# Attention steps of one key block for two heads, with the keys' low parts in two matmuls of 64 rows

**Profiler page.** One profiled execution on the slowest core, in us unless ns is written; L12 is line 12 of the kernel. 1 busy time (PEld: TensorE's weight loads), 2 busy tenths in 40 slices (PEclk: granted clock), 3 DMA queues, 4 the chain that ended last, 5 costly groups with the idle time before them and its releaser, 6 DMA issues.

```text
span 3037.3 us, 86161 instructions
## 1 busy us (share of the span) xinstructions
PE 2855.0 (94%) x38213; PEld 2010.3 (66%) x38277; DVE 2066.7 (68%) x2883; ACT 1904.1 (63%) x2363; POOL 1019.2 (34%) x662
## 2 busy tenths in 40 slices
PE   4999999989989989999999999999989999999996
PEld 3666667666656665767676666677666667666674
DVE  6878788889867663333333333348879999898975
ACT  5666666766655655556555656557666667676764
POOL 2333333322767520000000000015555566555544
PEclk8999999999999999999999999999999999999997
DMA  3122222101423111211212211110111111111101
GB/s 105 57 95 77 92 81 90 51 28 40 139 91 108 50 38 43 71 65 65 86 50 79 72 65 63 50 36 23 35 52 49 45 52 46 45 40 47 37 23 45
DMA packets 111014, 184.13 MB, mean 61 GB/s; under 512 B 12648, under 2 KB 78128, under 8 KB 110640
## 3 DMA queue, kind: packets, MB, share of 16 engines
q1 hardware_dynamic: 98352, 145.04, 14.6%
q0 software_dynamic: 12288, 33.57, 3.3%
HBM read 92.58 MB, written 85.98 MB: 59 GB/s over the span
## 4 chain that ended last, share of the span: by engine, by line
PE 76%; DVE 10%; issue 6%; ACT 5%; POOL 2%; DMA 1%; SPq 0%; another core or an unknown queue 0%; DVEq 0%; ACTq 0%; POOLq 0%
PE pair L580 22%; PE bank L655 14%; PE pair L641 13%; PE bank L602 6%; PE bank L610 6%; PE bank L600 6%; DVE arena L1146 4%; ACT arena L801 3%; PE bank L564 2%; PE bank L523 2%; PE bank L625 1%; POOL w_lo L1251 1%; PE bank L552 1%; PE bank L535 1%; DVE q_n L1069 1%
## 5 line engine op out<-in xcount | busy, mean ns | idle before, releaser
L1146 DVE TENSOR_TENSOR arena<-arena 128x1024 bf16<-128x1024 f32 x854 | 1120.6, 1324 | 290.9 <-ACT arena L801 264.7
L801 ACT ACTIVATE arena<-pair 128x1024 f32<-128x1024 f32 x1024 | 1038.5, 1022 | 420.8 <-PE pair L580 387.3
L580 PE MATMUL pair<-qT,kT 128*128 128x512 f16 x4096 | 1066.1, 383 | 50.7 <-ACT arena L801 48.1
L1264 POOL TENSOR_TENSOR arena<-arena 128x1024 bf16<-128x1024 f32 x170 | 352.3, 2073 | 1382.3 <-ACT arena L801 1376.9
L600 PEld LDWEIGHTS bank<-vhl,arena 128*128 128x128 bf16 x8192 | 592.2, 99 | 132.1 <-issue 14.4
L602 PE MATMUL bank<-vhl,arena 128*128 128x64 bf16 x8192 | 656.6, 195 | 9.3 <-issue 9.3
L600 PE MATMUL bank<-vhl,arena 128*128 128x65 bf16 x8192 | 654.4, 193 | 9.4 <-issue 9.4
L602 PEld LDWEIGHTS bank<-vhl,arena 128*128 128x128 bf16 x8192 | 553.6, 98 | 132.9 <-issue 14.8
L580 PEld LDWEIGHTS pair<-qT,kT 128*128 128x128 f16 x4096 | 341.7, 98 | 313.5 <-ACT arena L801 56.5
L610 PE MATMUL bank<-vhl,arena 128*128 128x65 bf16 x8192 | 422.1, 194 | 16.7 <-issue 9.2
L817 ACT ACTIVATE h_f<-pair,b1T 128x512 f32<-128x512 f32 x320 | 219.3, 685 | 334.1 <-PE pair L641 334.0
(11 more groups left out here) (191 smaller groups left out, 2391.6 us busy)
## 6 DMA issues: line engine op xcount, KB each, us to landing
routed_rows<-h_f SPq DMA_DIRECT2D x80, 256.0 KB, 3.8
att<-routed_rows SPq DMA_DIRECT2D x40, 512.0 KB, 4.4
expert_rows<-att SPq DMA_DIRECT2D x40, 512.0 KB, 2.9
raw<-in_L_ffn_w SPq DMA_DIRECT2D x32, 512.0 KB
xn_rows<-s_hl SPq DMA_DIRECT2D x16, 512.0 KB, 3.0
xT_out<-xn_rows SPq DMA_DIRECT2D x64, 128.0 KB
w_lo<-in_L_attn_x SPq DMA_DIRECT2D x64, 128.0 KB
out<-w_lo SPq DMA_DIRECT2D x64, 128.0 KB
```

The costliest lines, as they stand in the source:

```text
L580: t = nc.tensor.matmul(pairs[n % 2][:, i * BANK:(i + 1) * BANK], kT[b % 2][:, part, kb * P:(kb + 1) * P], qT[g % 2][:, h, :], start=(part ...
L801: nc.scalar.activation(p_f32[:, n % NP, :], pairs[n % 2][:, :], ACT.Exp).then_inc(exped, 1)
L1146: nc.vector.tensor_tensor(p_lo[:, n % NP, :], p_f32[:, n % NP, :], p_top[:, n % NP, :, 1], ALU.subtract).then_inc(lowed, 1)
L1264: nc.gpsimd.tensor_tensor(p_lo[:, n % NP, :], p_f32[:, n % NP, :], p_top[:, n % NP, :, 1], ALU.subtract).then_inc(lowed_pool, 1)
```

**Old kernel.**

| | before |
|---|---|
| median of 3 runs | 3035.11 us (3035.08 to 3036.11) |
| profiled execution, its own time | 3039.06 us |
| its span | 3037.3 us |
| TensorE matmuls busy | 2855.0 us (94%) |
| VectorE busy | 2066.7 us (68%) |
| ScalarE busy | 1904.1 us (63%) |
| GpSimd busy | 1019.2 us (34%) |
| mean granted TensorE clock, share of full speed | 0.979 |
| chain that ended last | TensorE 76%, VectorE 10%, issue 6%, ScalarE 5% |

**Reference program.**

```python
xn = layer_norm(x, norm_g)
q, kv = xn @ Wq, xn @ Wkv                  # 8 heads of 64; one head of keys and values
k, v = kv[..., :dh], kv[..., dh:]
q, k = l2norm(q * SCALE), l2norm(k)        # SCALE = 16
q, k = q * sqrt(SCALE), k * sqrt(SCALE)
sim = einsum('bhid,bjd->bhij', q, k)
out = einsum('bhij,bjd->bhid', softmax(sim), v)
s = layer_norm(out.reshape(b, n, h * dh) @ Wout, out_norm_g)
x = x + s * silu(mixture_of_experts(xn))
```

**Modification.** A step is now one key block for two neighbouring heads. The two heads meet the keys' high parts in one matmul of 128 rows each; the keys' low parts meet the queries' high parts alone, in a matmul of 64 rows for each head, the first in rows 0 to 63 and the second in rows 64 to 127. The product of the two low parts is left out. For that, the queries of odd heads are stored with the low part first. Two heads are accumulated at a time, so the accumulators of the weighed values take three banks instead of two, and the side chains have one bank instead of two. The weighing matmuls are in order of heads, and the wait for the low parts stands ahead of all of them. Some side chains have other slots, and the reciprocals of the sums have two buffers.

```diff
-    NPAIR = KB // 2
-    STEPS = H * NPAIR
+    STEPS = H // 2 * KB
...
-    S_AT = [3 * g for g in range(BG)] + [base[0] + 24 * (g - BG) + 12 for g in range(BG, NG)]
+    S_AT = [3 * g for g in range(BG)] + [base[0] + 24 * (g - BG) + 3 for g in range(BG, NG)]
...
-            O_AT.append(base[g + 1] + 16 * j + 9)
+            O_AT.append(base[g + 1] + 16 * j + 10)
...
-        acc_banks = banks[0:2]
+        acc_banks = banks[0:3]
-        side_banks = [b[:, :] for b in banks[2:4]]
+        side_banks = [banks[3][:, :]]
...
-        qhl = sb("qhl", [P, H, 2, DH], F16)
+        qhl = sb("qhl", [P, H // 2, 4, DH], F16)
+        q_his, q_los = qhl[:, :, 0:4:3, :], qhl[:, :, 1:3, :]
...
             def scores(n):
-                g, h, pr, _ = step(n)
+                g, h, kb = step(n)
...
+                pair, K, Q, keys = pairs[n % 2], kT[b % 2], qT[g % 2], slice(kb * P, (kb + 1) * P)
                 for i in range(2):
-                    kb = 2 * pr + i
-                    for part in range(2):
-                        t = nc.tensor.matmul(pairs[n % 2][:, i * BANK:(i + 1) * BANK],
-                                             kT[b % 2][:, part, kb * P:(kb + 1) * P], qT[g % 2][:, h, :],
-                                             start=(part == 0), stop=(part == 1))
+                    nc.tensor.matmul(pair[:, i * BANK:(i + 1) * BANK], K[:, 0, keys], Q[:, h + i, :],
+                                     start=True, stop=False)
+
+                for i in range(2):
+                    rows = slice(i * DH, (i + 1) * DH)
+                    t = nc.tensor.matmul(pair[:, i * BANK:(i + 1) * BANK], K[rows, 1, keys], Q[rows, h + i, :],
+                                         start=False, stop=True)
                 t.then_inc(scored, 1)
...
             def weigh(n):
...
+                pe.wait_ge(*low_done(n))
...
-                if pr == 0:
-                    pe.wait_ge(divided, hh - 1)
                 for i in range(2):
-                    kb = 2 * pr + i
+                    hh = g * H + h + i
+                    bank = acc_banks[hh % 3]
+                    if kb == 0:
+                        pe.wait_ge(divided, hh - 2)
                     for qb in range(GT):
...
-                pe.wait_ge(*low_done(n))
-                for i in range(2):
-                    kb = 2 * pr + i
                     for qb in range(GT):
```

More of the change, by code:

```diff
@@ L182, in step @@
     def step(n):
-        hh, pr = divmod(n, NPAIR)
-        g, h = divmod(hh, H)
-        return g, h, pr, hh
+        g, rest = divmod(n, STEPS)
+        return g, 2 * (rest // KB), rest % KB
     with ExitStack() as ctx:
@@ L256, in build_program @@
         att = [sb(f"att{i}", [P, GT, H, DH], F32) for i in range(2)]
-        oden = sb("oden", [P, GT, 1], F32)
+        oden = [sb(f"oden{i}", [P, GT, 1], F32) for i in range(2)]
         o_rest = sb("o_rest", [P, INNER], BF16)
@@ L335, in build_program @@
                              "q_hi", "q_lo", "q_turned", "qT_copied")]
-        scored, exped, lowed, lowed_pool, weighed = [sem(n) for n in (
-            "scored", "exped", "lowed", "lowed_pool", "weighed")]
+        scored, exped, lowed, lowed_pool, first_weighed, weighed = [sem(n) for n in (
+            "scored", "exped", "lowed", "lowed_pool", "first_weighed", "weighed")]
         head_inv, divided = sem("head_inv"), sem("divided")
@@ L535, in prepare_q @@
                     t = nc.tensor.transpose(view[:, h * P:(h + 1) * P],
-                                            qhl[:, h, :, :].rearrange("p a b -> p (a b)"), ident16[:, :])
+                                            qhl[:, h // 2, 2 * (h % 2):2 * (h % 2) + 2, :].rearrange(
+                                                "p a b -> p (a b)"), ident16[:, :])
                 t.then_inc(q_turned, 1)
@@ L569, in scores @@
             def scores(n):
-                g, h, pr, _ = step(n)
+                g, h, kb = step(n)
                 b = g // BG
                 pe.wait_ge(qT_copied, GT * (g + 1))
-                pe.wait_ge(kT_copied, BG * b + 2 * pr // GT + 1)
+                pe.wait_ge(kT_copied, BG * b + kb // GT + 1)
                 if n == CUT:
@@ L576, in scores @@
                 pe.wait_ge(exped, n - 1)
+                pair, K, Q, keys = pairs[n % 2], kT[b % 2], qT[g % 2], slice(kb * P, (kb + 1) * P)
                 for i in range(2):
-                    kb = 2 * pr + i
-                    for part in range(2):
-                        t = nc.tensor.matmul(pairs[n % 2][:, i * BANK:(i + 1) * BANK],
-                                             kT[b % 2][:, part, kb * P:(kb + 1) * P], qT[g % 2][:, h, :],
-                                             start=(part == 0), stop=(part == 1))
+                    nc.tensor.matmul(pair[:, i * BANK:(i + 1) * BANK], K[:, 0, keys], Q[:, h + i, :],
[4 more added lines that the diff above has]
+                                         start=False, stop=True)
                 t.then_inc(scored, 1)
             def weigh(n):
-                g, h, pr, hh = step(n)
-                b, s, bank = g // BG, n % NP, acc_banks[hh % 2]
+                g, h, kb = step(n)
+                b, s = g // BG, n % NP
                 V = vhl[b % 2]
                 pe.wait_ge(exped, n + 1)
-                pe.wait_ge(v_split, BG * b + 2 * pr // GT + 1)
+                pe.wait_ge(v_split, BG * b + kb // GT + 1)
+                pe.wait_ge(*low_done(n))
                 if n == CUT:
                     pe.wait_ge(y_done, FG * GT)
-                if pr == 0:
-                    pe.wait_ge(divided, hh - 1)
+                    pe.wait_ge(xgT_copied, 2 * FG)
                 for i in range(2):
-                    kb = 2 * pr + i
+                    hh = g * H + h + i
+                    bank = acc_banks[hh % 3]
+                    if kb == 0:
+                        pe.wait_ge(divided, hh - 2)
                     for qb in range(GT):
@@ L611, in weigh @@
                                              start=False, stop=(kb == KB - 1), skip_group_check=True)
+                    if i == 0 and kb == KB - 1:
+                        t.then_inc(first_weighed, 1)
                 t.then_inc(weighed, 1)
@@ L617, in turn_gathered @@
                 for half in range(2):
-                    bank, free = side.take(xgT_copied, 2 * fg + half + 1)
+                    if half:
+                        bank = acc_banks[2][:, :]
+                        pe.wait_ge(divided, (XG + 1) * H)
+                        pe.wait_ge(xgT_copied, 2 * fg)
+                    else:
+                        bank, free = side.take(xgT_copied, 2 * fg + 1)
+                        pe.wait_ge(*free)
                     where["xgT", fg, half] = bank
-                    pe.wait_ge(*free)
                     view = bank.bitcast(F16)
@@ L649, in second_layer @@
                 pe.wait_ge(h_rest, FC * (fg + 1))
-                pe.wait_ge(divided, CUT // NPAIR)
+                pe.wait_ge(divided, (XG + 1) * H)
                 pe.wait_ge(y_done, k - 1)
@@ L766, in prepare_q @@
                 act.wait_ge(q_turned, t_id)
-                cast(qhl[:, :, 0, :], q_n[:, :, :]).then_inc(q_hi, 1)
+                cast(q_his, q_n[:, :, :].rearrange("p (a b) n -> p a b n", b=2)).then_inc(q_hi, 1)
                 yield from clock.at(Q_AT[t_id] + Q_TURN)
@@ L1073, in prepare_q @@
                 dve.wait_ge(q_hi, t_id + 1)
-                nc.vector.tensor_tensor(qhl[:, :, 1, :], q_n[:, :, :], qhl[:, :, 0, :],
+                nc.vector.tensor_tensor(q_los, q_n[:, :, :].rearrange("p (a b) n -> p a b n", b=2), q_his,
                                         ALU.subtract).then_inc(q_lo, 1)
@@ L1126, in divide @@
                 g, h = divmod(hh, H)
[L1127 to L1130, removed]
+                acc = acc_banks[hh % 3][:, 0:GT * (DH + 1)].rearrange("p (j n) -> p j n", j=GT)
+                yield from clock.at(place["weigh", hh // 2 * KB + KB - 1] + 1)
+                if h % 2:
+                    dve.wait_ge(weighed, (hh // 2 + 1) * KB)
+                else:
+                    dve.wait_ge(first_weighed, hh // 2 + 1)
+                dve.wait_ge(divided, hh - 1)
+                nc.vector.reciprocal(oden[hh % 2][:, :, :], acc[:, :, DH:DH + 1]).then_inc(head_inv, 1)
                 dve.wait_ge(head_inv, hh + 1)
@@ L1140, in divide @@
                 nc.vector.tensor_tensor(att[g % 2][:, :, h, :], acc[:, :, 0:DH],
-                                        oden[:, :, :].to_broadcast([P, GT, DH]), ALU.mult).then_inc(divided, 1)
+                                        oden[hh % 2][:, :, :].to_broadcast([P, GT, DH]), ALU.mult).then_inc(divided, 1)
             def low(n):
```

**After the run.** Run time went up by 5.1%.

| | before | after |
|---|---|---|
| median | 3034.07 us (8 runs, 3028.44 to 3036.71) | 3187.57 us (8 runs, 3183.51 to 3192.18) |
| ratio to before | | 1.0506, 95% interval 1.0495 to 1.0518 |
| span of the profiled execution | 3037.3 us | 3187.1 us |
| mean granted TensorE clock, share of full speed | 0.979 | 0.959 |

What follows compares the result with a forecast made beforehand. Outside the expert layers TensorE was taken to bound the kernel, with VectorE close behind. The sum was 3035 - 145 (gain) + 65 (row changes) + 10 (one side bank) = 2965 us, between 2880 and 3075 us.

Steps and rivals of the forecast that it cites:

- changes of rows: Attention steps on TensorE: the array changes between 128 and 64 rows twice a step, 0.03 us each time, 65 us in all.
- one side bank: Projections, turns and logits share one accumulator bank and wait for each ScalarE copy: 0.15 us for 64 query tiles, 10 us.
- the low parts waited for from the start: Weighing now waits for the low parts from its start, with four steps of lead: little cost.
- Three streams of four: Score matmuls: two of 64 rows stream side by side, saving 0.215 us a step, 220 us at most over 1024 steps.
- VectorE takes over: Attention steps: with TensorE at 1.63 us, VectorE at 94% busy makes a step 1.79 us, bounding the gain at some 145 us.
- The way to a slower kernel: Each change of shape empties the array, exposing up to 0.32 us a step against 0.215 saved: about 3140 us, chance 0.27.

**Why the prediction was wrong.**

Forecast was 2965 us, between 2880 and 3075; measured 3187.57 us. The main cause of the slower time is a wait that the forecast did not have: at the start of a pair of heads TensorE waits for VectorE to divide the sums of the pair before, 167.3 us in all, 62 waits of 2.7 us for 64 pairs. The changed kernel with nothing altered but the place of one division on VectorE, ahead of a low part instead of behind the next one, waited 15.3 us there and took 3023.99 us, 163.6 us less. That explains the loss. Without the wait the kernel is still only 0.3% faster than before (ratio 0.9969), because of a second step, the price of a change between 128 and 64 rows.

- **The wait left out.** The forecast went through the new costs as: changes of rows 65 us, one side bank 10 us, the low parts waited for from the start, little (and of these the last was right: TensorE's waits for low parts came to 3.5 us). It read the three accumulator banks only as a bank less for the side chains. But two heads at a time in three banks means that the second head of a pair takes the bank that the pair before has just filled. The diff said so: the wait for a division that was one head back, eight steps, came to be on a head whose last weighing was one step back, while the division stayed in the slot behind the weighing, where VectorE first makes a low part that hangs on TensorE's own next scores. From the trace of the kernel before the price could have been estimated: exponential 1.02 us, low part 1.2 to 1.4 us and division 0.6 us, less the 0.4 us of half a step of weighing that TensorE still has to do, about 2.5 us for each of 64 pairs, 160 us.
- **Three streams of four, 0.215 us a step off.** The forecast counted on the two matmuls of 64 rows to stream at the same time. Right as a mechanism: they do run side by side, since with both put into the same half of the rows, the scores of a step took 0.21 us more (1.06 against 0.85). The Trainium skill, TensorE: Matmul & The Clock Gate, section Part 3: Packing small matmuls, says that matmuls with few rows in different row groups run concurrently, and the trace agrees, with 0.402 us for a pair of which each lasts 0.398 us.
- **0.03 us lost at each change of rows.** Mis-sized, and with its true size the term that ate the gain: the traces show gaps of 0.09 and 0.115 us, 0.205 a step, three times the 0.06 put down. (In 1024 steps 0.06 us make 61 us; the forecast wrote 65.) The scores hold TensorE for 0.85 us with the tiling and 0.86 without, and the tiling put alone into the kernel before brought 0.9966 (0.9947 to 0.9985), about 10 us. The gaps go with weight loads that no longer run ahead under the matmuls before them: the load of the first weighing matmul started with its matmul, where before it started 0.21 us ahead. That the one is the reason of the other was only read from the rows. The Trainium skill, TensorEngine Tiling (Array Packing), section Tiling Modes, says that a change of the tiling mode drains TensorE; these gaps fit with that, though the rows do not show the array itself run empty.
- **VectorE takes over, 145 us at most.** The forecast held the gain to what VectorE at 94% busy would allow, 1.79 us a step. Not put to the test, since TensorE's step did not become shorter; in a late stretch of 670 us VectorE fell to 521.46 us busy, from 583.94. The sum was also at odds with this step: with TensorE at 1.63 us a step behind VectorE's 1.79, 0.06 us for changes of rows would have had room, and yet they were added in full.
- **One accumulator bank for the side chains, 10 us.** Not seen: with the division moved and all matmuls over 128 rows, what is left of the change, one side bank, three banks of values and the order by heads, took 0.9957 (0.9942 to 0.9972) of the time before. No run has the side bank alone.
- **The way to a slower kernel.** Its 3140 us, given a chance of 0.27, lie near the measured time, but for another reason, so that is luck. Emptying the array twice a step was put at 0.32 us; it was 0.205, just under what was saved. The changed kernel with all matmuls over 128 rows, so with no change of rows at all, took 1.0505 of the time before, as slow as the change itself.

The granted clock, 0.959 against 0.979 of full speed before, goes with the same wait: with the division moved it was 0.981. The busy times tell the parts. From the changed kernel to the one with the division moved the span fell by 166.0 us; TensorE stood idle 113.8 us less and was busy 52.2 us less, with the same 38213 matmuls. So about a third of the gain is matmuls that ran faster, which is put down to the clock by inference: the expert layers' second line, outside the attention steps, is 425.7 us busy in both kernels. The idle time fell by less than the 152.0 us that the wait for the division lost (167.3 - 15.3), because other waits grew, that for exponentials from 8.2 to 28.1 us.

**What to carry to other kernels.**

When a step takes up more work at a time than before, count again how long a buffer lies between its last use and its next: three banks for two heads at a time leave half a step where two banks for one head left eight. Then look where the engine that frees the buffer does it in its own order: 0.6 us of division behind a low part that waits for the waiting engine itself cost 167 us of waiting, and moving it ahead made the kernel 163.6 us faster. And a matmul of half the rows is worth what it saves less two changes of shape; here 0.215 us against 0.205 us a step. By that sum it would take several such matmuls in a row, between the same two changes, to gain; no run here tried it.

**What the hardware showed that was not expected.**

A change between matmuls of 128 and of 64 rows cost about 0.1 us each way on TensorE, 0.09 into the halves and 0.115 back. The first weight load behind a change started with its matmul, where in the kernel before the load of the first weighing matmul ran 0.21 us ahead of it.

The clock can fall after such a wait, and late. In the changed kernel TensorE went on at 2334.74 us after a wait of 2.46 us for the division; at 2335.13 two matmuls of 512 columns still took 0.59 us, from 2335.97 the weighing matmuls followed each other every 0.05 us instead of 0.03, and at 2337.28 two matmuls of 512 columns took 1.04. The windows of three stretches, the last column but two the granted clock (1.00 is the level of 2.4 GHz, 0.50 that of 1.2):

```profile
2334.74:2335.95 1.21, 1.21 (x16) 0.58 (x16) 1.06 (x3) 0.00 (x0) 0.34 (x1) 1.00 0.31 95
2335.97:2339.30 3.33, 3.33 (x40) 2.06 (x39) 0.00 (x0) 1.42 (x2) 1.89 (x1) 0.50 0.09 32
2339.40:2341.00 1.60, 1.60 (x33) 0.95 (x31) 1.04 (x1) 1.31 (x3) 0.00 (x0) 1.00 0.00 0
```

TensorE was busy all through these three stretches and the clock fell 1.2 us after it had gone on, so a slow matmul is not always to be put down to what comes right ahead of it. Behind a wait as long, the one that ended at 2139.26, the clock stayed at 1.00 from 2139 to 2155 us; that the wait of 2.46 us brought the fall about is thus not shown for the single case, only that with the division moved the mean clock rose from 0.959 to 0.981.
